# A four-layer GNN on one core: edge merges walked in 14 chunks taken by turns from both ends, score arithmetic moved to PSUM operands, and the tables between stages laid out in 4 KB lines

**Profiler page.** How to read it: one execution, slowest core, us unless ns; L and a number is a source line. 1 busy time by engine, 2 the same in 40 slices (tenths; PEclk the granted TensorE clock), 3 DMA queues, 4 the chain that set the end, 5 groups by cost and what they waited for, 6 DMA issues and landing times. The chain is left out here.

```text
span 8245.1 us, 149719 instructions
## 1 busy us (share of the span) xinstructions
PE 5872.9 (71%) x21822; PEld 3639.1 (44%) x21823; DVE 5193.8 (63%) x17420; ACT 3106.2 (38%) x9803; POOL 4876.8 (59%) x6036
## 2 busy tenths in 40 slices
PE   4997999046769998676999877677666769600476
PEld 3771344025544444454444344444324558500365
DVE  5999888034569996455666555555773549633764
ACT  2990355004555553355444311111112557400156
POOL 1557777757622223764777677777567743477442
PEclk8995899568999999898999988888897989855799
DMA  2661000027966665697888755555105987522267
GB/s 90 211 209 19 1 1 1 1 84 238 306 227 246 245 246 192 203 301 258 314 313 311 278 187 188 188 192 184 41 12 177 294 276 226 163 54 55 62 214 228
DMA packets 801333, 1450.33 MB, mean 176 GB/s; under 512 B 136831, under 2 KB 543383, under 8 KB 801236
## 3 DMA queue, kind: packets, MB, share of 16 engines
q1 hardware_dynamic: 236788, 752.87, 26.6%
q10 hardware_dynamic: 413792, 410.91, 15.6%
q0 software_dynamic: 150656, 285.54, 12.3%
HBM read 803.24 MB, written 645.70 MB: 176 GB/s over the span
## 5 line engine op out<-in xcount | busy, mean ns | idle before, releaser
L1176 PE MATMUL merge_banks<-merge_rows,merge_mask 128*128 x6264 | 1648.1, 420 | 686.8 <-SPq L1145 406.1
L1176 PEld LDWEIGHTS merge_banks<-merge_rows,merge_mask 128*128 128x128 f32 x6264 | 1264.8, 209 | 1070.1 <-issue 885.9
L1158 DVE TENSOR_SCALAR merge_mask<-ramp,dst_at,soft_at_step 128x128 f32<-128x128 f32 x2349 | 843.2, 366 | 987.7 <-PE merge_banks L1176 862.0
L1270 POOL DMA_INDIRECT merge_rows<-h,merge_take_i x1176 | 1127.5, 959 | 565.5 <-issue 291.9
L1812 PE MATMUL node_p_out<-w,node_h_t 128*128 128x259 f32 (+2 forms) x4704 | 1439.2, 429 | 26.9 <-ACT node_h_t L1851 25.6
L1208 ACT COPY merge_total<-merge_banks 128x256 f32<-128x256 f32 x1568 | 577.4, 369 | 1164.3 <-PE merge_banks L1176 1053.8
L1725 POOL TENSOR_TENSOR node_inv_std<-node_var,node_minus_half 128x4 f32<-128x4 f32 x392 | 445.8, 1137 | 872.5 <-DVE node_var L1662 537.5
L1812 PEld LDWEIGHTS node_p_out<-w,node_h_t 128*128 128x128 f32 x4704 | 746.7, 191 | 286.7 <-issue 217.4
L1790 PE MATMUL node_p_turn<-ident,node_xn 128*128 128x128 f32 x3136 | 619.7, 280 | 187.4 <-DVE node_xn L1619 100.2
L1812 PE MATMUL node_p_out<-w,node_kept_t 128*128 128x512 f32 x1568 | 741.4, 596 | 0.0
L1790 PEld LDWEIGHTS node_p_turn<-ident,node_xn 128*128 128x128 f32 x3136 | 407.7, 142 | 725.0 <-issue 449.3
(11 more groups left out here) (485 smaller groups left out, 10602.6 us busy)
## 6 DMA issues: line engine op xcount, KB each, us to landing
merge_held<-own ACTq DMA_DIRECT2D x196, 512.0 KB
x<-merge_total ACTq DMA_DIRECT2D x196, 512.0 KB
node_x<-x SPq DMA_DIRECT2D x196, 512.0 KB, 6.2
node_x<-in_x SPq DMA_DIRECT2D x194, 512.0 KB
h<-node_rows_h SPq DMA_DIRECT2D x98, 512.0 KB
merge_held<-h ACTq DMA_DIRECT2D x98, 512.0 KB
mix<-merge_total ACTq DMA_DIRECT2D x98, 512.0 KB
node_mixed<-mix SPq DMA_DIRECT2D x98, 512.0 KB, 4.2
```

Source lines behind the costliest of these rows:

```text
L1158: ins = nc.vector.tensor_scalar(mask[j][:], k.ramp[:, 0:P], columns(k.dst_at, s), columns(weight, s), ALU.is_equal, ALU.mult)
L1176: nc.tensor.matmul(banks[:, bass.ds(nc.s_assert_within(at[2 * j + 1], 0, (BANKS - 1) * 512, skip_runtime_bounds_check_because=small), D)], ...
L1270: nc.gpsimd.indirect_dma_start(rows[:, (j + n) * D:(j + n + 1) * D], None, table, bass.IndirectOffsetOnAxis(take_i[:, j + n:j + n + 1], 0) ...
```

**Timings so far.**

- median of the runs: 8230.51 us (8223.3 to 8243.03, 3 runs)
- profiled execution, its own time: 8246.78 us
- its span in the trace: 8245.1 us
- PE busy: 5872.9 us (71%)
- VectorE (DVE) busy: 5193.8 us (63%)
- GpSimd (POOL) busy: 4876.8 us (59%)
- ScalarE (ACT) busy: 3106.2 us (38%)
- mean HBM traffic: 176 GB/s
- mean granted TensorE clock: 0.867 of full speed

**Reference program.**

```
dst = minimum(50000 * uniform(50000) ** 2, 49999); sort edges by dst
h = relu(layernorm(x)); x = x + L0(h)   # hyperbolic GNN: softmax of a_s(src)+a_t(dst) over dst, weighted sum
h = relu(layernorm(x)); x = x + L1(h)   # segment_sum(edge_weight * (h @ w_nbr)[src], dst) + h @ w_own + bias
h = relu(layernorm(x)); x = x + L2(h)   # z = leaky(proj_s[src] + proj_t[dst]); softmax of z @ W_attn over src;
                                        # segment_sum(h[src] * alpha, dst) @ W_fc.T + b_fc
h = relu(layernorm(x)); x = x + L3(h)   # 4 heads: messages of 64, softmax over dst, segment_sum, concatenated
...
```

**Patch.**

- The 98 groups of node tiles are flushed in another order. They are cut into 14 chunks of 28 tiles, and the merge takes chunk 0, 13, 1, 12, 2 and so on. The plan stage computes the tables for this order (steps, places, an edge tile for each slot). An edge tile that touches two chunks is gathered in both, so a merge has `k.V` = 408 edge slots instead of 392; the number of steps stays 783. The three gathering merges get 14 buffers for the node rows and 7 for the sums (4 and 4 before; 2 and 2 in the last merge).
- In the scoring of layer 2, ScalarE copies one gathered row to PSUM and computes the 0.2 multiple into PSUM; the add, the maximum and the reduction on VectorE each take one operand from PSUM. The attention row lies in PSUM too. The products of that stage have two PSUM banks instead of four.
- The tables that merges read and write as node rows (mix0, own1, x2, own2, x3) are kept in the group's layout, 4 KB per partition and group. The tables that are gathered by row (h1, from_src, to_dst, h3, h2) are now stored by tile in lines of one row (1 KB; 544 bytes for h3), where a line held four rows before. Layer 1's load of x is by tile as well.

```diff
+CHUNKS = 14
+CT = 28
+
+
+def chunk_at(q):
+
+    return q // 2 if q % 2 == 0 else CHUNKS - 1 - q // 2
...
+            half = CHUNKS // 2
+            last_of = left[:].rearrange("p (c t) -> p c t", t=CT)[:, :, CT - 1]
+            nc.vector.tensor_copy(until[:, 0::2], last_of[:, 0:half])
+            nc.vector.tensor_copy(until[:, 1::2], last_of[:, half:CHUNKS][:, ::-1])
+            nc.vector.tensor_copy(begin[:, 2::2], last_of[:, 0:half - 1])
+            chain(nc.vector.tensor_copy(begin[:, 1::2], last_of[:, half - 1:CHUNKS - 1][:, ::-1]))
+            chain(nc.vector.tensor_tensor(length[:], until[:], begin[:], ALU.subtract))
+            chain(nc.vector.tensor_tensor_scan(upto[:], length[:], zeros[:], 0.0, ALU.add, ALU.add))
+            chain(nc.vector.tensor_tensor(turn_in[:, 0, :], upto[:], length[:], ALU.subtract))
+            chain(nc.vector.tensor_tensor(moved[:, 0, :], begin[:], turn_in[:, 0, :], ALU.subtract))
+            chain(nc.vector.tensor_tensor(turn_in[:, 1, :], turn_in[:, 0, :], back[:], ALU.subtract))
+            chain(nc.vector.tensor_tensor(moved[:, 2, :], moved[:, 0, :], edge_back[:], ALU.add))
+            nc.vector.tensor_copy(turn_in[:, 2:5, 0:1], moved[:, :, 0:1])
+            chain(nc.vector.tensor_tensor(turn_in[:, 2:5, 1:CHUNKS], moved[:, :, 1:CHUNKS], moved[:, :, 0:CHUNKS - 1], ALU.subtract))
+            dve.sem_inc(to_turn, 1)
...
+            for n, h in enumerate(halves):
+                ins = nc.vector.tensor_tensor(at_step[:, h], wide[:, h], p_step[n][:, 0:HALF], ALU.add)
+            chain(ins)
             for b in range(B):
-                chain(nc.vector.tensor_scalar(flushed[b][:], wide[:], last_col[:, b:b + 1], None, ALU.is_gt))
+                ins = nc.vector.tensor_scalar(flushed[b][:], at_step[:], last_col[:, b:b + 1], None, ALU.is_gt)
+            chain(ins)
             dve.sem_inc(flushed_n, 1)
...
+            for b in range(SB):
+                ins = nc.vector.tensor_scalar(over[b][:], wide[:, 0:V], place_col[:, b:b + 1], None, ALU.is_ge)
+            chain(ins)
+            dve.sem_inc(over_n, 1)
...
-    NT, K, NI, LAG = k.NT, k.K, k.NT // U, 4
+    NT, K, V, LAG = k.NT, k.K, k.V, 4
+    HELD, TOTAL = (2, 2) if heads is not None else (14, 7)
     groups = NT // G
     places, needs = ph.sb("places", [1, 2 * (K + 1)], I32), ph.sb("needs", [1, (K + 1) // 2], I32)
-    flush_at, free_at = ph.sb("flush_at", [1, NT], I32), ph.sb("free_at", [1, NT], I32)
+    flush_at, free_at = ph.sb("flush_at", [1, NT], I32), ph.sb("free_at", [1, V], I32)
+    edge_at = ph.sb("edge_at", [1, V], I32)
     rows = ph.sb("rows", [P, R * D])
     take_i = ph.sb("take_i", [P, R], I32)
     mask = [ph.sb(f"mask{j}", [P, P]) for j in range(U)]
-    held = [ph.sb(f"held{h}", [P, G, D]) for h in range(S)]
-    T = S
-    total = [ph.sb(f"total{h}", [P, G, D]) for h in range(T)]
+    held = [ph.sb(f"held{h}", [P, G, D]) for h in range(HELD)]
+    total = [ph.sb(f"total{h}", [P, G, D]) for h in range(TOTAL)]
...
             def hold(q):
 
-                act.dma_start(held[q.h][:], tile_rows(base, q.H * ROWS)).then_inc(held_got[q.h], 16)
+                if base.shape[1] == G * D:
+                    act.dma_start(held[q.held][:].rearrange("p g f -> p (g f)"), turned_group(base, q.group())
+                                  ).then_inc(held_got[q.held], 16)
+                else:
+                    act.dma_start(held[q.held][:], tile_rows(base, q.group() * ROWS)).then_inc(held_got[q.held], 16)
...
+            TURN = 2 * CT // G
+
+            class At:
+
+
+                def __init__(self, i, w):
+                    self.i, self.w = i + w // TURN, w % TURN
+                    self.fixed = isinstance(i, int)
+                    self.end = self.fixed and self.i >= groups // TURN
+                    self.held, self.total, self.side = self.w % HELD, self.w % TOTAL, self.w % 2
+                    self.held_uses = self.i * (TURN // HELD) + self.w // HELD
+                    self.total_uses = self.i * (TURN // TOTAL) + self.w // TOTAL
+
+                def group(self):
+
+                    per = TURN // 2
+                    return self.i * per + self.w if self.w < per else groups - per + (self.w - per) - self.i * per
+
...
             def flush(q):
-                if q.h == 0:
-                    left = NT - q.H * G if isinstance(q.H, int) else S * G
-                    at[:] = counts(act, flush_at, q.H * G, min(S * G, left))
-                seeds = not (isinstance(q.H, int) and q.H + 2 >= groups)
+                H = q.i * TURN + q.w
+                if q.w % 4 == 0:
+                    at[:] = counts(act, flush_at, H * G, min(4, TURN - q.w) * G)
+                ahead = q.later(2)
                 for g in range(G):
-                    act.wait_ge(steps, at[q.h * G + g])
-                    if g == 0 and not q.new:
-                        act.wait_ge(put[q.h], 16 * q.i)
-                    nc.scalar.copy(total[q.h][:, g, :], bank(q, g)).then_inc(kept, 1)
-                    if seeds:
-                        act.wait_ge(kept, G * q.H + g + 1)
-                        seed(q.next().next(), g)
+                    act.wait_ge(steps, at[q.w % 4 * G + g])
+                    if g == 0 and not (q.fixed and q.total_uses == 0):
+                        act.wait_ge(put[q.total], q.stored(q.total_uses))
+                    nc.scalar.copy(total[q.total][:, g, :], bank(q, g)).then_inc(kept, 1)
+                    if not ahead.end:
+                        act.wait_ge(kept, H * G + g + 1)
+                        seed(ahead, g)
                 rows_out = ROWS
-                if out.shape[0] == k.N and isinstance(q.H, int):
-                    rows_out = max(0, min(ROWS, k.N - q.H * ROWS))
+                if out.shape[0] == k.N and q.fixed:
+                    rows_out = max(0, min(ROWS, k.N - q.group() * ROWS))
                 whole, part = rows_out // P, rows_out % P
-                act.wait_ge(kept, G * q.H + G)
-                if whole:
-                    act.dma_start(tile_rows(out, q.H * ROWS, whole), total[q.h][:, 0:whole, :]).then_inc(put[q.h], 16)
+                act.wait_ge(kept, H * G + G)
+                if out.shape[1] == G * D:
+                    act.dma_start(turned_group(out, q.group()), total[q.total][:].rearrange("p g f -> p (g f)")
+                                  ).then_inc(put[q.total], 16)
+                elif whole:
+                    act.dma_start(tile_rows(out, q.group() * ROWS, whole), total[q.total][:, 0:whole, :]).then_inc(put[q.total], 16)
                 if part:
-                    act.dma_start(out[q.H * ROWS + whole * P:q.H * ROWS + rows_out, :], total[q.h][0:part, whole, :]
-                                  ).then_inc(put[q.h], 16)
-                if not (isinstance(q.H, int) and q.H + 2 + S >= groups):
-                    act.wait_ge(seeded, G * q.H + 3 * G)
-                    hold(Group(q.H + 2 + S, (q.h + 2) % S, None, groups))
-
-            for n in range(S):
-                hold(Group(n, n, 0, groups))
+                    begin = q.group() * ROWS + whole * P
+                    act.dma_start(out[begin:begin + part, :], total[q.total][0:part, whole, :]).then_inc(put[q.total], 16)
+                coming = q.later(2 + HELD)
+                if not coming.end:
+                    act.wait_ge(seeded, H * G + 3 * G)
+                    hold(coming)
...
+            turns = groups // TURN
+
+            def turn(i):
+                for w in range(TURN):
+                    flush(At(i, w))
+            turn(0)
+            with act.Fori(1, turns - 2) as i:
+                turn(i)
+            turn(turns - 2)
+            turn(turns - 1)
...
-                nc.gpsimd.tensor_copy(take_i[:, slot:slot + LAG], columns(k.src_i, t, LAG)).then_inc(indexed, 1)
+                nc.gpsimd.tensor_copy(take_i[:, slot:slot + LAG], columns(k.src_v, t, LAG)).then_inc(indexed, 1)
...
+                    edges = edge_tiles(pool, t, LAG)
                     for n in range(LAG):
                         nc.gpsimd.tensor_tensor(
                             rows[:, (j + n) * D:(j + n + 1) * D].rearrange("p (h f) -> p h f", h=4),
-                            message(t + n).rearrange("p (o f) -> p o f", o=1).to_broadcast([P, 4, 64]),
-                            power(t + n).rearrange("p (h o) -> p h o", o=1).to_broadcast([P, 4, 64]), ALU.mult
+                            message(edges[n]).rearrange("p (o f) -> p o f", o=1).to_broadcast([P, 4, 64]),
+                            power(edges[n]).rearrange("p (h o) -> p h o", o=1).to_broadcast([P, 4, 64]), ALU.mult
...
-            with pool.Fori(1, NT // R) as i:
+            with pool.Fori(1, V // R) as i:
...
-                sp.dma_start(mixed[q.h][:], group_rows(mixed_in, q.H * ROWS)).then_inc(mixed_got[q.h], 16)
+                sp.dma_start(mixed[q.h][:].rearrange("p g f -> p (g f)"), turned_group(mixed_in, q.H)).then_inc(mixed_got[q.h], 16)
...
```

(125 more changed lines are left out.)

214 lines of the change are left out of this document (148 added, 66 removed).

**Estimate beforehand.** Gathering merges were taken as bound by DMA traffic (502 us) and gathers (518 us), scoring by GpSimd's gathers. Savings of 180 + 40 + 85 less 45 us gave 260 us, so 7970 us, between 7890 and 8110.

**Effect.** Faster: a run takes 1.7% less time than it did.

The changed kernel takes 8092.62 us (median of 4 runs, 8088.59 to 8102.23) against 8236.23 us (median of 4 runs), a ratio of 0.9826 (95% interval 0.9813 to 0.984): 144 us faster. The page after, in part: the span, the busy time of each engine, and the gathers of the merges and of the scoring (mean ns, then idle time before them).

A forecast was written before the change was run, and what follows sets the result against it.

The forecast's parts named there:

- the merges: Four merges: chunks by turns mix gather and DMA loads, saving 60 us in each of three and 40 in the last.
- the narrower lines: Tables stored in lines of 1 KB and 544 bytes, above all h3: 20 us lost by estimate.
- The scoring stage: Scoring of layer 2: if VectorE's two-SBUF-operand passes lengthen GpSimd's 784 gathers, 94 us go; 85 us taken.
- The plan stage: Plan stage, before the merges: 25 us longer by estimate.
- the way to a slower time: Merges wait at chunk switches for ring or ScalarE loop; longer scoring chain cancels cheaper gathers: about 8290 us; slower: 0.07.

**Why the prediction held in its range, and where its terms missed.**

The forecast was 7970 us between 7890 and 8110, and the kernel took 8092.6 us. The range of 220 us held it by 17 us, but the gain was 144 us instead of 260, and one term of the sum, the merges, was mis-sized by 140 us. That the time still lies in the range is in part luck: with the 20 us that the forecast charged for the narrower lines, and that did not come, it would have been 8113 us.

**The scoring stage, forecast 85 us, measured 83.5 us.** The step was that two-operand passes of VectorE lengthen GpSimd's gathers, which set the stage's pace. The gathers went from 1062 and 1072 ns over the whole stage to 966 and 949, their idle time stayed at 105 and 119 us, and 784 gathers account for 86 us. With the same instructions and the three operands back in SBUF, the gathers took 1032 and 1014 ns, the stage 1090 us instead of 1027, and the kernel 0.7% more. So the place of the operands is shown to give 63 us; the remaining 21 us are not settled.

**The plan stage, forecast 25 us longer, measured 24.5 us** (40.6 us before, 65.1 after).

**The narrower lines, forecast 20 us, measured nothing.** With the tables laid out as before the kernel took 8097.0 us, and the node pass of layer 3, with lines of 544 bytes, 359.6 us against 356.2 before.

**The merges, forecast 220 us, measured 80 us. This is the step that failed.** The forecast took the traffic of a merge over its highest rate (502 us) and the gathers over their pace (518 us), and assumed that the new order would let both run nearly throughout, at 565 us. It left ScalarE out, which was busy for only 277 of the 624 us of the first merge. The merges with gathers took 605, 594 and 587 us. Three things stand in the way, each with its number:

- Chunk 0 has over a quarter of the edge tiles and 28 of the 392 node tiles. It took 152 us by turns and 159 us in rising order: the order can't shorten it, and 14 prefetched groups fill its spare DMA only in part (share 0.58). It holds 113 of the 408 gathers, which at 1.27 us each are 144 us.
- A node-heavy chunk runs at ScalarE's pace. Per group of four tiles ScalarE needs 3.9 us for eight copies, two DMA issues and their registers, and each fourth group 6.2 us, which is 31 us for a chunk. In rising order ten of the fourteen chunks already took 25 to 36 us, so the new order had little to shorten. An edge-heavy chunk runs at the pace of the gathers: chunk 1 took 49 us with 38 gathers, 1.29 us each. With chunks of 28 tiles side by side the merge alternates between the two limits; by the code GpSimd gathers at most 16 tiles ahead, less than such a chunk holds, but no run changed that ring.
- The loop of ScalarE, now 14 groups long, stands still for 4.1 to 6.3 us at each of three branches in the first two merges, 32 us in all, and code is loaded there; the kernel before never waits over 0.3 us, nor does the changed one in its last two merges. With the loop written out the kernel took 8047.7 us, 45 us less: 39 us in the first two merges, none in the third, 15 us in the last, where the groups got shorter. The forecast had named a longer ScalarE loop, but only as the way to a slower time, and gave it no term.

The main cause of the measured outcome: the gathers of the scoring got shorter (83.5 us), and the order shortened the merges by 54 to 78 us. With the chunks in rising order and all else kept, the merges took 2364 us in all, against 2286 by turns and 2366 before; up to 24 of these 78 us are gaps at ScalarE's branches, which the rising order had in two more merges. What the larger buffers add was not tried alone. The order could not give more because no single limit remained: with the copies that seed the PSUM banks cut to 8 of 256 columns, 82 us of ScalarE's time per merge, the four merges fell by 29 us in all; with the loads of node rows cut by half, by 48 us; with both, by 83 us. Traffic alone, at 0.84 of the DMA's time behind chunk 0, was not the wall either. How merges with smaller chunks or a longer ring would run was not tried.

**What to carry to other kernels.**

Two bounds that lie close together (502 and 518 us here, 587 to 605 measured) are no estimate of a mixed stage. It is safer to sum the larger of the limits over the pieces in which the new order walks, and check first how long the largest piece takes by itself. For the second merge this comes, as an estimate from the figures above, to 562 us (144, 47 and 37 us for the gathers of chunks 0, 1 and 2, 31 us for ScalarE in nine others, 28 and 27 us for the last two), against 518 us for the larger bound and 594 us measured, 15 us of these in the three gaps. For an engine that copies and also issues DMAs, take the pace from the start-to-start distance of its rounds in the timeline (4.5 us for four tiles here), since its busy share (44%) leaves out the register loads and the DMA issues. Where GpSimd's gathers set the pace, move one operand of VectorE's two-operand passes to PSUM, and measure the stage again. After a change to a loop, look in every stage at the time from its branch to the next instruction: it was 0.3 us in one merge and 5.5 us in another of the same code, and a run that undoes one thing can move such gaps too, so that its difference is not that one thing alone.

**What was not expected of the hardware.**

- The same ScalarE loop of 14 groups left the queue empty for 4.1 to 6.3 us behind each of its branches in the first two merges and for 0.3 us in the third and last; in rising order all twelve branches showed 3.8 to 5.7 us. A body of four groups never showed more than 0.3 us (84 branches in the kernel before). The DMA queue named "instruction" carried 15 packets of 8 KB from the first branch to the end of the loop in the second merge and none in the third, so the length of the body alone does not decide it; what does stays open.
- A ScalarE copy of 128x8 took 168 ns and one of 128x256 376 ns: with 97% of the columns gone, 45% of the time stays.
- Lines of 4 KB instead of 1 KB in the merges' loads and stores changed neither the merges (2286 and 2288 us) nor the kernel (8092.6 and 8097.0 us), though the packets of the queue that carries them (q10) fell from 413,792 to 188,000.
